# A ViT layer on one core: where B's load, its scale and its split stand beside Wo's, and when the last rows of the second norm are turned

**Profiler page.** How to read it: one execution, slowest core, us unless ns; L and a number is a source line. 1 busy time by engine, 2 the same in 40 slices (tenths; PEclk the granted TensorE clock), 3 DMA queues, 4 the chain that set the end, 5 groups by cost and what they waited for, 6 DMA issues and landing times.

```text
span 1414.3 us, 39864 instructions
## 1 busy us (share of the span) xinstructions
PE 1276.2 (90%) x15492; PEld 865.5 (61%) x15492; DVE 1028.6 (73%) x1740; ACT 717.6 (51%) x2795; POOL 213.6 (15%) x436
## 2 busy tenths in 40 slices
PE   2588445899999999999999999999999999999975
PEld 2466345666666666666666666666666666666632
DVE  7878775677777777777777777777777777777632
ACT  3343263555555555555555555555555555555510
POOL 1678200111111111111111110001111111100000
PEclk9989867999999999999999999999999999999987
DMA  5379732455555555555555545555555554555321
GB/s 206 76 174 269 190 95 46 91 114 113 113 113 114 113 114 113 114 113 114 113 114 113 113 106 109 113 97 122 99 117 104 115 112 109 104 113 104 77 61 52
DMA packets 339129, 161.22 MB, mean 114 GB/s; under 512 B 303504, under 2 KB 322064, under 8 KB 338976
## 3 DMA queue, kind: packets, MB, share of 16 engines
q1 hardware_dynamic: 338976, 158.84, 51.0%
HBM read 49.75 MB, written 33.55 MB: 59 GB/s over the span
## 4 chain that ended last, share of the span: by engine, by line
PE 81%; DVE 7%; ACT 4%; DMA 3%; SPq 2%; issue 1%; POOL 1%; DVEq 0%; ACTq 0%; POOLq 0%
PE ps L543 49%; PE ps L556 24%; PE ps L574 3%; PE ps L591 3%; ACT arena L827 2%; PE ps L491 2%; SPq L364 2%; DMA h_rows<-arena 1%; DVE scales L972 1%; DMA arena<-arena 1%; DVE wo_s L1108 1%; ACT wqkv_s L721 1%; DVE scales L1290 0%; POOL arena L875 0%; DMA arena<-in_x 0%
## 5 line engine op out<-in xcount | busy, mean ns | idle before, releaser
L827 ACT ACTIVATE arena<-arena 128x64 f32<-128x64 f32 x1024 | 339.9, 333 | 45.6 <-DVE arena L1215 45.6
L556 PE MATMUL ps<-arena,wqkv_s 128*128 128x128 f16 x6144 | 357.7, 220 | 0.0
L556 PEld LDWEIGHTS ps<-arena,wqkv_s 128*128 128x128 f16 x6144 | 352.0, 99 | 0.6
L543 PE MATMUL ps<-wo_s,arena 128*128 128x512 f16 x1536 | 339.0, 381 | 3.4 <-DVE arena L1087 3.3
L543 PEld LDWEIGHTS ps<-wo_s,arena 128*128 128x128 f16 x1536 | 150.2, 98 | 187.6 <-issue 8.3
L893 POOL TENSOR_SCALAR arena<-arena 128x1 f32<-128x1 f32 x64 | 37.3, 583 | 1050.4 <-DVE arena L1168 844.1
L827 ACT ACTIVATION_READ_ACCUMULATOR arena<-arena 128x1 f32 x1024 | 191.9, 187 | 0.0
L543 PE MATMUL ps<-wb_s,arena 128*128 128x512 f16 x768 | 175.2, 386 | 11.0 <-DMA arena<-arena 11.0
L543 PE MATMUL ps<-wa_s,arena 128*128 128x512 f16 x768 | 177.6, 382 | 0.0
L747 ACT ACTIVATE arena<-ps 128x512 f16<-128x512 f32 x128 | 76.4, 597 | 198.4 <-PE ps L556 180.0
L1087 DVE TENSOR_TENSOR arena<-ps,arena 128x512 f16<-128x512 f32 x128 | 85.2, 686 | 109.2 <-ACT arena L747 109.2
(11 more groups left out here) (152 smaller groups left out, 1389.1 us busy)
## 6 DMA issues: line engine op xcount, KB each, us to landing
arena<-h_rows SPq DMA_DIRECT2D x64, 512.0 KB, 4.3
h_rows<-arena SPq DMA_DIRECT2D x64, 256.0 KB, 4.3
out_rows<-arena SPq DMA_DIRECT2D x32, 512.0 KB, 3.5
stage<-in_L_attn_Wqkv SPq DMA_DIRECT2D x1, 4352.0 KB, 13.5
stage<-in_L_attn_Wo SPq DMA_DIRECT2D x8, 512.0 KB, 5.7
arena<-in_x SPq DMA_DIRECT2D x16, 128.0 KB, 4.4
wb_s<-in_L_ffn_A_w SPq DMA_DIRECT2D x1, 2048.0 KB, 18.2
stage<-in_L_ffn_B_w SPq DMA_DIRECT2D x1, 2048.0 KB, 8.6
```

What stands on the lines that cost most here:

```text
L543: mm = pe.matmul(dst, xt[:, s, k, :], w[:, ws, k, cols], start=(k == 0 and n == 0), stop=(k == ktiles - 1 and n == 2))
L556: mm = pe.matmul(bank[BANK_OF[user]][:, (m % 4) * P:(m % 4 + 1) * P], wqkv_s[:, ws, k, m * P:(m + 1) * P], x1T[:, s, k, :], start=(k == 0 ...
L827: ins = act.activation(v, v, ACT.Exp, bias=nmax[:, h:h + 1], accum_out=ssum[:, h:h + 1])
```

**Starting point.**

- median of 3 runs: 1419.34 us (1412.71 to 1419.52)
- profiled execution, its own time: 1416.1 us
- its span in the trace: 1414.3 us
- TensorE matmul busy: 1276.2 us, 90% of the span
- VectorE busy: 1028.6 us, 73%
- ScalarE busy: 717.6 us, 51%
- chain that ended last, by engine: TensorE 81%, VectorE 7%, ScalarE 4%, DMA 3%

**Task.**

```python
h = tok(abslog, phase, x)                      # (64, 64, 1024), a sum over 64 modes
def attn(v):                                   # v = layernorm(h), 32 heads of 32, one key/value head
    qkv = v @ Wqkv
    q, k, v_ = split(qkv)                      # 1024, 32, 32 columns
    probs = softmax(causal(q @ k.T * 32**-0.5 + alibi))
    return (probs @ v_).reshape(B, S, 1024) @ Wo
def ffn(v):                                    # v = layernorm(h), 64 experts of rank 8, top 16
    gate = softmax_over_top16((v @ Wq.T) @ keys.T)
    z = (v @ A.T).reshape(B, S, 64, 8) * gate[..., None]
    return z.reshape(B, S, 512) @ B_w.T * 2
h = h + attn(layernorm(h))
h = h + ffn(layernorm(h))
```

**Modification.** In the fill: B is loaded at the start into a view of `wo_s` (where Wo's splits go later), its maximum and scale are taken beside A's at the end of the first phase, and its eight pieces follow A's, four of them between the row statistics and the normalisation of tile 0 and four behind the rows of tile 0, all before TensorE enters tile 0. Wo's maximum is taken in one piece behind them. In step 0 the rows of tile 1 are normalised and split (`high_rows`, `low_rows`) ahead of Wo's splits; VectorE's four parts of Wo's split stand behind the four `biased` and both `row_max` of tile 0 and ahead of its `scale`. In the drain: in step 32 the remainder of the last tile's second-norm rows (`low_x2`) and their transpose (`turn_x2`) stand ahead of `result`, and no longer at the head of step 33.

```diff
--- before.py
+++ after.py
@@ -145,13 +145,14 @@
...
         wo_s = sb("wo_s", [P, 2, KT, HID], F16)
         stage = sb("stage", [P, KT * QKV])
+        stage_b = wo_s[:, :, :, :].rearrange("p s k n -> p (s k n)").bitcast(F32)[:, 0:ZT * HID]
         stage_a = wb_s[:, :, :, :].rearrange("p s k n -> p (s k n)").bitcast(F32)
...
         keys_s = sb("keys_s", [P, RDIM])
         keysT_s = sb("keysT_s", [RDIM, NE])
-        RW, QW, AW, OW, BW = range(5)
+        RW, QW, AW, BW, OW = range(5)
 
@@ -300,7 +301,7 @@
...
             if w == AW:
                 return stage_a.rearrange("p (m k) -> p m k", m=ZT), wa_s
-            return stage[:, 0:ZT * HID].rearrange("p (m k) -> p m k", m=KT), wb_s
+            return stage_b.rearrange("p (m k) -> p m k", m=KT), wb_s
 
@@ -348,6 +349,8 @@
...
             sp.dma_start(stage_a.rearrange("p (m k) -> p m k", m=ZT),
                          aw.rearrange("(m p) k -> p m k", p=P)).then_inc(a_in, 16)
+            sp.dma_start(stage_b.rearrange("p (m k) -> p m k", m=KT),
+                         bw.rearrange("(m p) k -> p m k", p=P)).then_inc(b_in, 16)
 
@@ -390,18 +393,18 @@
...
                              alibi_v[n // 2, n % 2]).then_inc(alibi_in, 16)
 
+            def turn_x2(i):
+
+                wait(sp, x2_lo, i - 1)
+                apart(sp)
+                if not isinstance(i, int) or i > 2:
+                    filled(sp, "z", i - 1)
+                apart(sp)
+                sp.dma_start_transpose(x2T.rearrange("p s k t -> p (s k) t"), x_rows).then_inc(x2_turned, 16)
+
             def step(i, odd, on):
-                if isinstance(i, int) and i == 0:
-                    sp.wait_ge(wo_lo, WO_PARTS // 2)
-                    sp.dma_start(stage[:, 0:ZT * HID].rearrange("p (m k) -> p m k", m=KT),
-                                 bw.rearrange("(m p) k -> p m k", p=P)).then_inc(b_in, 16)
-                if on("ffn"):
-                    wait(sp, x2_lo, i - 1)
-                    apart(sp)
-                    if not isinstance(i, int) or i > 2:
-                        filled(sp, "z", i - 1)
-                    apart(sp)
-                    sp.dma_start_transpose(x2T.rearrange("p s k t -> p (s k) t"), x_rows).then_inc(x2_turned, 16)
+                if on("ffn") and not (isinstance(i, int) and i == LAST):
+                    turn_x2(i)
                 if on("ffn"):
@@ -434,6 +437,8 @@
...
                         sp.dma_start_transpose(pT[:, p].rearrange("w s u t -> w (s u) t"),
                                                p_rows[:, p].rearrange("t s w -> t (s w)")).then_inc(probs_turned[p], 16)
+                if isinstance(i, int) and i == TILES:
+                    turn_x2(LAST)
                 if on("ffn"):
@@ -511,24 +516,23 @@
...
             pe.wait_ge(krow_ready, SEQ)
             spread_max(AW, bank["sc3"][:, 0:P])
+            spread_max(BW, bank["sc2"][:, 0:P])
 
...
                 w, g, part = PREPS[n]
                 src, _ = ffn_weight(w)
-                if n in (0, KT):
-                    pe.wait_ge(wscale, w + 1)
-                if KT <= n < KT + 4:
-                    take_bank(pe, f"s_{n % 4}", 1)
+                if n == 0:
+                    pe.wait_ge(wscale, BW + 1)
                 wait(pe, prep_free, n - 3)
...
                 mm.then_inc(prep_full, 1)
 
-            for n in range(KT):
+            for n in range(len(PREPS)):
                 prepare(n)
-            pe.wait_ge(prep_free, KT)
+            pe.wait_ge(prep_free, len(PREPS))
 
@@ -609,36 +613,23 @@
...
                     pe.wait_ge(router_lo, 1)
                     pe.wait_ge(blocks_zero, 1)
-                preparing = isinstance(i, int) and i == 1
                 if on("attn"):
...
                     if isinstance(i, int) and i == 0:
                         spread_max(OW, bank["sc3"][:, 0:P])
-                    if preparing:
-                        take_bank(pe, "s_3", i)
-                        spread_max(BW, bank["sc3"][:, 0:P])
                     take_bank(pe, "q_0", i)
...
                         if m == 3:
                             fill("q_0", i, mm)
-                        if preparing:
-                            prepare(KT + m)
                     wait(pe, keys_copied, i + 1)
...
                     take_bank(pe, "q_1", i)
                     q_tiles("q_1", 4, 6)
-                    if preparing:
-                        for n in (4, 5):
-                            prepare(KT + n)
                     fill("q_1", i, q_tiles("q_1", 6, 8))
-                if preparing:
-                    for n in (6, 7):
-                        prepare(KT + n)
-                    pe.wait_ge(prep_free, len(PREPS))
                 last = isinstance(i, int) and i == TILES
@@ -737,8 +728,8 @@
...
                                scale=scales[:, OW, 4:5]).then_inc(wo_hi, 1)
 
-            act.wait_ge(wscale, AW + 1)
-            for n in range(KT):
+            act.wait_ge(wscale, BW + 1)
+            for n in range(KT + 4):
                 prepare(n)
@@ -746,11 +737,19 @@
...
                 act.activation(dst, bank[BANK_OF[user]], cp).then_inc(done, 1)
 
+            def high_rows(i, on):
+
+                wait(act, xn1_ready, i + 2)
+                if on("ffn"):
+                    wait(act, x2_turned, 16 * (i - 1))
+                elif on("attn"):
+                    wait(act, x1_turned, 16 * (i + 1))
+                act.activation(x_rows[:, 0:HID], xn1, cp).then_inc(x1_hi, 1)
+
             def halves(t, k0, nk):
...
 
             def step(i, odd, on):
-                preparing = isinstance(i, int) and i == 1
                 if on("ffn"):
@@ -767,12 +766,6 @@
...
                                                  bank["small"][b * 64:(b + 1) * 64, DH:2 * DH], cp)
                     ins.then_inc(free["small"], 1)
-                    if preparing:
-                        for n in range(4):
-                            prepare(KT + n)
-                    if isinstance(i, int) and i == 0:
-                        act.wait_ge(wscale, OW + 1)
-                        split_wo(0)
                     hi("q_0", i, halves(qT, 0, 4), q_hi)
@@ -783,21 +776,19 @@
...
                     act.activation(v_blk[odd][:, 0, :], v_rows, cp).then_inc(v_hi, 1)
                     if isinstance(i, int) and i == 0:
+                        high_rows(i, on)
+                        act.wait_ge(wscale, OW + 1)
+                        split_wo(0)
                         split_wo(1)
-                    if preparing:
-                        for n in range(4, 8):
-                            prepare(KT + n)
                     hi("q_1", i, halves(qT, 4, 4), q_hi)
...
                         split_wo(2)
                         split_wo(3)
-                if on("next"):
-                    wait(act, xn1_ready, i + 2)
-                    if on("ffn"):
-                        wait(act, x2_turned, 16 * (i - 1))
-                    elif on("attn"):
-                        wait(act, x1_turned, 16 * (i + 1))
-                    act.activation(x_rows[:, 0:HID], xn1, cp).then_inc(x1_hi, 1)
+                if on("next") and not (isinstance(i, int) and i == 0):
+                    high_rows(i, on)
+                if isinstance(i, int) and i == -1:
+                    for n in range(KT + 4, len(PREPS)):
+                        prepare(n)
                 last = isinstance(i, int) and i == TILES
@@ -1062,10 +1053,10 @@
...
             dve.wait_ge(a_in, 16)
             weight_max(AW, stage_a)
-            dve.wait_ge(wo_in, 16 * KT)
-            wo_cut = KT // 4 * HID
-            dve.tensor_reduce(scales[:, OW, 1:2], stage[:, 0:wo_cut], AX, ALU.max, apply_absolute_value=True)
+            dve.wait_ge(b_in, 16)
+            weight_max(BW, stage_b)
             weight_scale(AW, bank["sc3"][:, 0:P])
+            weight_scale(BW, bank["sc2"][:, 0:P])
             inv = [scales[:, w, 5:6] for w in range(5)]
@@ -1079,6 +1070,7 @@
...
                 prepare(n)
             link(dve.scalar_tensor_tensor(c_score, inv[QW], SOFT_SCALE, inv[QW], ALU.mult, ALU.mult))
+            link(dve.scalar_tensor_tensor(c_ffn, inv[AW], FFN_SCALE, inv[BW], ALU.mult, ALU.mult))
             phase1_over(dve)
@@ -1110,13 +1102,27 @@
...
                                          ALU.mult, ALU.subtract).then_inc(wo_lo, 1)
 
+            def low_rows(i):
+
+                wait(dve, x1_hi, i + 2)
+                dve.tensor_tensor(x_rows[:, HID:2 * HID], xn1, x_rows[:, 0:HID], ALU.subtract).then_inc(x1_lo, 1)
+
+            def low_x2(i):
+
+                wait(dve, x2_hi, i - 1)
+                dve.tensor_tensor(x_rows[:, HID:2 * HID], xn2, x_rows[:, 0:HID], ALU.subtract).then_inc(x2_lo, 1)
+
             def step(i, odd, on):
-                if on("ffn"):
-                    wait(dve, x2_hi, i - 1)
-                    dve.tensor_tensor(x_rows[:, HID:2 * HID], xn2, x_rows[:, 0:HID], ALU.subtract).then_inc(x2_lo, 1)
```

(44 more changed lines are left out.)

**Effect.** The edit saved 1.5% of the run time.

The changed kernel took 1391.43 us in the median of 4 runs (1389.27 to 1395.14), beside 1416.03 us for the kernel before. The ratio is 0.9845, with a 95% interval of 0.9817 to 0.9873: about 22 us, or 1.5%, faster; the two medians lie 24.6 us apart.

What follows compares the result with a forecast made beforehand. The prediction took the start of the first projection to bound the fill and the engines' serial waits the drain. Some 14 us plus 8 us made 22 us from 1419.3: 1397 us, 8 times in 10 within 1388 to 1408.

Steps and rivals of the forecast that it cites:

- premise: From the first projection on, TensorE is busy without a break, so the fill counts by that projection's start, 249.65 us before.
- 14 in the fill: Fill: the first projection starts near 235.5 us, some 14 us earlier than the 249.65 us before the change.
- B's maximum, scale and pieces: Fill, behind tile 0's probabilities: without these, tile 1's key, q tiles, scores and attention need about 12 us to the projection.
- The step that needs mending: the rows: Fill: tile 1's rows, turned early, let TensorE do its key, value and first q products during tile 0's softmax; no separate size.
- The price, Wo's maximum and splits: Fill: Wo's maximum about 8.7 us for 6.55; tile 0's q product 5.5 us later, probabilities some 5 later, near 223.
- The drain: Last tile: turning its rows under the previous tile's f removes the 6.53 us wait; A product gains about 1.5; 8 us.
- The strongest way to the other side: B's load delays first-phase transfers, Wo's work holds tile 0's probabilities over 20 us more; about 1421 us; within 0.5%: chance 0.05.

**Why the prediction was right.**

The prediction put the change at 22 us faster, 1397 us, from 14 us in the fill and 8 in the drain. The measured ratio gives 22 us, and both terms came out close. Its premise, that TensorE works nearly without a break from the first projection on, held: from there to f of the next-to-last tile (f is the product with B's splits) it was busy 1112 of 1126 us, before and after. The measured median, 1391.43 us, is 5.6 below 1397; 3.3 of that is the kernel before, which took 1416.03 us in these runs where the forecast set out from 1419.34.

**The main cause: B's maximum, scale and pieces left the stretch in which TensorE had to wait for them.** Before the change TensorE stood 10.47 us in step 1 for B's largest magnitude and then met B's eight pieces between its q tiles. The chain of waits of the kernel before, from the end of tile 0's probabilities on, runs through them (start, length, engine, what, line, count; L972 is B's maximum, L470 its spreading, L525 and L1076 are its pieces):

```profile
216.34 1.23 DVE stage L1257
217.56 4.34 DVE scales L972
...
222.04 0.77 PE ps L470 x2
...
236.88 1.97 PE ps L525 x8
...
243.24 1.42 DVE wb_s L1076 x2
```

With them at the end of the first phase, the stretch from tile 0's key and value product to the first projection fell from 73.51 us to 58.07: the part behind the end of tile 0's probabilities from 32.08 us to 12.15 (forecast was about 12), the part ahead of it, where all work on Wo stands, rose from 41.43 to 45.92. With tile 1's rows put back late it was still 58.46 us, and the kernel's ratio was 0.9848 against 0.9845 for the whole change; with those rows early but B left in its old place it was 72.66 us and the ratio 1.0003. How the gain divides between B's maximum and its pieces was not tried, and no run moved B without Wo's maximum and splits; that the work on Wo is not the cause is read from the two parts of the stretch.

**The step that needs mending: the rows.** The prediction gave the early turn of tile 1's rows as a reason why TensorE could do that tile's first products during tile 0's softmax. It was not needed: what had kept tile 1's first q product behind the softmax was B's maximum, ahead of it in TensorE's order, and with the rows late that product still ran before tile 0's probabilities were done. TensorE waits for ScalarE to be done with tile 0 in any case. With the rows early it does the products sooner and waits 13.40 us; with the rows late it waits 9.75 us ahead of them and 5.96 behind. The sum was not touched, because the prediction priced the end of that wait (tile 0's probabilities) and not its beginning.

**The price, Wo's maximum and splits: right.** Forecast was tile 0's first q product 5.5 us later and tile 0's probabilities ending near 223 us. Counted from the key and value product before it, the q product started 7.13 us behind it where it had been 2.57, so 4.6 us later; the probabilities ended at 223.89 us, counted the same way 4.5 us later. The chain of waits of the changed kernel shows the path (start, length, engine, what, line, count):

```profile
173.22 2.64 DVE wb_s L1067 x4
175.86 8.60 DVE scales L963
...
184.51 0.80 PE ps L475 x2
185.30 7.19 PE ps L560 x96
...
195.39 3.79 ACT wo_s L727 x2
...
205.66 9.05 DVE wo_s L1100 x4
...
221.57 1.06 ACT stage L809
...
223.62 0.44 PE ps L629
```

B's last four pieces, Wo's maximum, tile 0's q product, Wo's splits on ScalarE and on VectorE, tile 0's probabilities, tile 1. Taking Wo's maximum over 128 columns in place of 8192 brought the end of tile 0's probabilities 5.8 us nearer to the key and value product, though the reduction itself lost 8.4: the rest was hidden, since the q product then follows the key and value product without a wait and can start no sooner. The first projection came only 4.5 us nearer, because tile 1's second q product ran at a lower mean granted clock in that execution (0.66 for 0.80; 8.17 us for 6.81). The reduction's time goes with its columns: 4.41 us for 4096, 8.68 for 8192. The Trainium skill ("VectorE: DVE Perf Modes", the section "The perf-mode tier table") has `tensor_reduce` in its basic mode only, whatever the data; the trace agrees for float32, at 1.06 to 1.08 ns a column.

**The drain: right.** Forecast were 6.53 us of waiting and 1.5 us of clock. The wait went to nothing and the router and A products ran at a granted clock of 1.00 where it had been 0.75 (5.34 us for 6.69 in the A product, 0.86 for 1.46 in the router product). The last f product took 0.8 us of it back, 8.24 us for 7.42. Between the start of f of the next-to-last tile and the end there were 38.83 us before and 30.96 after; with the drain's part alone undone, 39.2 us.

**The strongest way to the other side did not happen.** It was that B's early load delays the first phase. The first chunk's products started at 50.15 us after the change and at 50.20 before, and tile 0's probabilities ended 1 us, not 20, behind the forecast.

**What to carry to other kernels.**

When two waits of one engine stand in a row and the event that ends the second does not depend on the first, shortening the first only lengthens the second, as here 13.99 and 10.47 us became 8.73 and 15.41 with the rows early alone; ask which event ends the last of them, and move the work on the way to that event. Weight preparation that sits in the first steps of a pipeline can go into an earlier stage that waits for transfers, but what it pushes back there can be on the path as well, as Wo's maximum was here, and has to be priced. In a drain, look for a transfer whose input is ready and issue it ahead of results that it doesn't need: here that saved a wait of 6.53 us, and the granted clock of the products behind it was 1.00 for 0.75.

**What the runs showed of the hardware that was not expected.**

The same 24 matmuls of the last f product, after the same idle time of 5.47 to 5.49 us, took from 6.75 to 8.24 us. These are busy times by stretch of the changed kernel (columns: the stretch, its length, busy time and count of TensorE's matmuls, of its weight loads, of VectorE, ScalarE and GpSimd, the granted clock, the DMA engines' share, GB/s; the first row holds the router and A products, the second the last f product):

```profile
1369.66:1375.80 6.14, 6.05 (x49) 2.95 (x47) 2.78 (x13) 0.26 (x1) 0.00 (x0) 1.00 0.21 85
1381.19:1389.50 8.31, 8.24 (x24) 2.99 (x24) 0.78 (x2) 0.00 (x0) 0.00 (x0) 0.65 0.00 0
```

and of the kernel with the short maximum of Wo:

```profile
1377.00:1383.70 6.70, 6.70 (x24) 2.60 (x24) 0.75 (x1) 0.00 (x0) 0.00 (x0) 0.79 0.00 0
```

The mean granted clock was 0.65 in the one and 0.79 in the other, a mix of the levels of 1.2 and 2.4 GHz (0.50 and 1.00): the engine came back to the higher one sooner or later within the product. Over the six traces the same wait ahead of this short product cost up to 1.5 us more in one execution than in another. The Trainium skill ("TensorE: Matmul & The Clock Gate", Part 1) says that in the kernels measured there the gate passed half of the clock or all of it and nothing between, and that the point of the change varies from run to run; the traces agree, with 1.00 through the stretch that no wait precedes, 0.50 through one in which TensorE had no matmul (165 to 176 us of the kernel before), and the two means above.

Issuing a transfer is not free of the transfers ahead of it. With B's load ahead of them in the queue at the start, the next two loads of x took 8.49 us to issue (7.86 to 8.49 in the four kernels with B early) where they took 2.18 before. In the kernel with only the rows early, the transpose issued right behind B's load took 8.32 us to issue, where 1.76 stands in the kernel before. That the load in flight is the reason is read from these pairs, not tried by itself. Neither held anything up here: TensorE's first chunk products started at 50.15 us with the x loads late and at 50.20 without, and behind the transpose TensorE waited for B's maximum anyway.
